# Storing the last batch chunk by chunk, and the end of the batch ahead of it by halves of pieces

**Trace summary.** One profiled execution on the slowest core, in us unless ns is written; L12 is line 12 of the kernel. 1 busy time (PEld: TensorE's weight loads), 2 busy tenths in 40 slices (PEclk: granted clock), 3 DMA queues, 4 the chain that ended last, 5 costly groups with the idle time before them and its releaser, 6 DMA issues.

```text
span 285.8 us, 4142 instructions
## 1 busy us (share of the span) xinstructions
PE 278.2 (97%) x1602; PEld 221.2 (77%) x1602; DVE 200.1 (70%) x214; ACT 110.3 (39%) x151; POOL 15.0 (5%) x46
## 2 busy tenths in 40 slices
PE   8999999999999999999999999999999999999990
PEld 5999999997766885888588668858885887688780
DVE  0052100077598999699789969996997899696892
ACT  0001201197785532734373355327342733540000
POOL 7600030000000000000000000000000000000000
PEclk9999999999999999999999999999999999999998
DMA  7999999999990067859958993998499579415596
GB/s 229 406 406 397 399 410 412 381 397 417 420 420 40 39 257 242 345 161 413 404 203 288 421 385 140 368 407 346 156 404 400 217 279 422 183 53 241 219 396 269
DMA packets 18439, 88.52 MB, mean 310 GB/s; under 512 B 2282, under 2 KB 4466, under 8 KB 10610
## 3 DMA queue, kind: packets, MB, share of 16 engines
q1 hardware_dynamic: 15264, 84.23, 75.1%
q10 hardware_dynamic: 3154, 4.01, 4.0%
HBM read 54.60 MB, written 33.55 MB: 308 GB/s over the span
## 4 chain that ended last, share of the span: by engine, by line
PE 97%; DVE 1%; DVEq 0%; issue 0%
PE bank_out L612 16%; PE bank_eh L716 11%; PE bank_eh L717 10%; PE bank_eh L718 10%; PE bank_eh L702 10%; PE bank_out L679 10%; PE bank_out L681 10%; PE bank_out L680 10%; PE bank_rl L612 3%; PE bank_eh L612 3%; PE bank_rl L648 1%; PE bank_eh L639 1%; PE bank_eh L728 1%; PE bank_rl L727 1%; PE bank_rl L735 1%; DVE x_ring L561 0%
## 5 line engine op out<-in xcount | busy, mean ns | idle before, releaser
L376 ACT ACTIVATE x_hi<-x_ring 128x1024 fp32r<-128x1024 f32 x64 | 67.3, 1061 | 54.2 <-PE bank_eh L718 53.8
L472 DVE TENSOR_TENSOR x_lo<-x_ring,x_hi 128x1024 fp32r<-128x1024 f32 x64 | 77.6, 1220 | 8.5 <-ACT x_hi L376 8.5
L561 DVE TENSOR_TENSOR x_ring<-bank_out,x_ring 128x1024 f32<-128x1024 f32 x60 | 73.1, 1218 | 2.7 <-PE bank_out L681 1.9
L716 PE MATMUL bank_eh<-x_hi,m_hi 128*128 128x512 f32 x128 | 50.7, 396 | 0.0
L717 PE MATMUL bank_eh<-x_lo,m_hi 128*128 128x512 f32 x128 | 49.9, 390 | 0.0
L718 PE MATMUL bank_eh<-x_hi,m_lo 128*128 128x512 f32 x128 | 49.8, 389 | 0.0
L679 PE MATMUL bank_out<-wh_hi,bw_hi 128*128 128x512 f32 x120 | 46.8, 390 | 0.0
L680 PE MATMUL bank_out<-wh_lo,bw_hi 128*128 128x512 f32 x120 | 46.7, 389 | 0.0
L681 PE MATMUL bank_out<-wh_hi,bw_lo 128*128 128x512 f32 x120 | 46.7, 389 | 0.0
L612 PE MATMUL bank_out<-pt,w_ring 128*128 128x136 f32 x288 | 34.5, 279 | 0.0
L612 PEld LDWEIGHTS bank_out<-pt,w_ring 128*128 128x128 f32 x288 | 33.9, 190 | 0.0
(11 more groups left out here) (89 smaller groups left out, 204.5 us busy)
## 6 DMA issues: line engine op xcount, KB each, us to landing
x_ring<-xT SPq DMA_DIRECT2D x32, 1024.0 KB, 7.7
outT<-x_ring SPq DMA_DIRECT2D x28, 1024.0 KB, 4.9
w_ring<-W SPq DMA_DIRECT2D x28, 512.0 KB, 10.9
outT<-x_ring SPq DMA_DIRECT2D x4, 512.0 KB, 4.3
w_ring<-W SPq DMA_DIRECT2D x6, 256.0 KB, 5.7
outT<-x_ring ACTq DMA_DIRECT2D x3, 512.0 KB, 4.7
x_ring<-loraB ACTq DMA_DIRECT2D x8, 128.0 KB, 10.2
la<-loraA ACTq DMA_DIRECT2D x8, 128.0 KB, 13.4
```

The lines of the kernel that those rows point to most:

```text
L376: act.activation(out, in_, ACT.Copy).then_inc(done, 1)
L472: dve.tensor_tensor(out, a, b, ALU.subtract).then_inc(done, 1)
L561: dve.tensor_tensor(x, out_bank(b, j)[:, :, :], x, ALU.add).then_inc(v_out, 1)
L716: mm(bank_h, m_hi[:, c, :], hi, start=(c == 0), stop=False)
```

**Starting point.**

| what | value |
|---|---|
| time, median of 3 (lowest to highest) | 287.5 us (287.3 to 287.58) |
| the profiled execution's own time, and its span | 287.64 us, 285.8 us |
| PE busy | 278.2 us (97%) |
| VectorE (DVE) busy | 200.1 us (70%) |
| ScalarE (ACT) busy | 110.3 us (39%) |
| DMA over the span | 88.52 MB, mean 310 GB/s |
| stores of the last batch | 7 of 512 KB, 2 of 256 KB |

**Task.**

```python
# x: (8, 512, 2048) f32; W: 2048x2048; 8 experts, R = 16
def L0_cond(x, adapter_mapping, W, b, lora_As, lora_Bs):      # SCALING = 2
    A, Bm = lora_As[adapter_mapping], lora_Bs[adapter_mapping]
    return einsum('bti,oi->bto', x, W) + b + einsum('btr,bro->bto', einsum('bti,bir->btr', x, A), Bm) * 2
def L0_ffn(y, route_w, A, Bw):                                # SCALING = 1
    topk_v, topk_idx = top_k(einsum('bsd,ed->bse', y, route_w), 1)
    route_weight = one_hot(topk_idx[..., 0], 8) * topk_v
    wh = route_weight[..., None] * einsum('bsd,erd->bser', y, A)
    return einsum('bser,eor->bso', wh, Bw)
out = x + L0_ffn(L0_cond(x, ...), route_w, A, Bw)
```

**Change tried.** The last two pieces of the batch ahead of the last are stored by pairs (512 KB), each as soon as that pair is added, from SyncE's queue. In the last batch VectorE adds chunk by chunk (16 adds instead of 7 + 2), TensorE signals every chunk, and every chunk is stored by itself (256 KB), even ones from ScalarE's queue and odd ones from SyncE's. The waits of TensorE for free banks are rewritten to the new count.

```diff
--- before.py
+++ after.py
@@ -240,13 +240,17 @@
                 return bank_out[j % 2]
             return (bank_eh, *bank_out, bank_rl)[j % 4]
 
-        def store_last(eng, c0, c1):
-
-            j = c0 // 2
-            k = NPIECES - NQ + 2 * T * j // PIECE
-            at = T * c0 % PIECE
-            eng.wait_ge(v_out, NP2 * (NB - 1) + (j + 1 if c1 - c0 == 2 else c1 - j))
-            eng.dma_start(outT[k, :, at:at + (c1 - c0) * T], x_ring[:, k % XRING, at:at + (c1 - c0) * T]).then_inc(d_last, 16)
+        def store_pair(eng, b, j):
+
+            k, at = NQ * b + 2 * T * j // PIECE, 2 * T * j % PIECE
+            eng.wait_ge(v_out, NP2 * b + j + 1)
+            eng.dma_start(outT[k, :, at:at + 2 * T], x_ring[:, k % XRING, at:at + 2 * T]).then_inc(d_last, 16)
+
+        def store_last(eng, c):
+
+            k, at = NQ * (NB - 1) + T * c // PIECE, T * c % PIECE
+            eng.wait_ge(v_out, NP2 * (NB - 1) + c + 1)
+            eng.dma_start(outT[k, :, at:at + T], x_ring[:, k % XRING, at:at + T]).then_inc(d_last, 16)
 
         block = ctx.enter_context(nc.Block())
 
@@ -297,17 +301,18 @@
             for k in range(NQ, XRING):
                 load_x(k)
             LAG = 2
-            LAST = NPIECES - NQ
+            LAST = NPIECES - NQ - NQ // 2
             for k in range(LAST):
                 store(k)
                 if k >= LAG and k - LAG + XRING < NPIECES:
                     load_x(k - LAG + XRING)
-            for j in range(0, NP2 - 1, 2):
-                store_last(sp, 2 * j, 2 * j + 2)
-            store_last(sp, C - 1, C)
+            for j in range(NP2 // 2, NP2):
+                store_pair(sp, NB - 2, j)
+            for c in range(1, C, 2):
+                store_last(sp, c)
             for s in range(XRING):
                 sp.wait_ge(d_out[s], 16 * len(range(s, LAST, XRING)))
-            sp.wait_ge(d_last, 16 * (NP2 + 1))
+            sp.wait_ge(d_last, 16 * (NP2 // 2 + C))
 
         @block.gpsimd
         def _(pool):
@@ -462,9 +467,8 @@
                 if b >= 2:
                     act.wait_ge(t_out, NP2 * (b - 1))
                 copy(wh_hi[b % 2][:, :], wh[:, :], a_wh)
-            for j in range(1, NP2 - 1, 2):
-                store_last(act, 2 * j, 2 * j + 2)
-            store_last(act, C - 2, C - 1)
+            for c in range(0, C, 2):
+                store_last(act, c)
 
         @block.vector
         def _(dve):
@@ -588,12 +592,10 @@
                 if b >= 1:
                     for j in range(NP2 - HELD[b] + 1, NP2):
                         add_x(b - 1, j)
-            for j in range(NP2 - 1):
-                add_x(NB - 1, j)
-            for i in range(2):
-                x = x_pair(NB - 1, NP2 - 1)[:, i, :]
-                dve.wait_ge(t_out, NP2 * NB - 1 + i + 1)
-                dve.tensor_tensor(x, out_bank(NB - 1, NP2 - 1)[:, i, :], x, ALU.add).then_inc(v_out, 1)
+            for c in range(C):
+                x = x_pair(NB - 1, c // 2)[:, c % 2, :]
+                dve.wait_ge(t_out, NP2 * (NB - 1) + c + 1)
+                dve.tensor_tensor(x, out_bank(NB - 1, c // 2)[:, c % 2, :], x, ALU.add).then_inc(v_out, 1)
 
         @block.tensor
         def _(pe):
@@ -667,7 +669,7 @@
                     pe.wait_ge(v_w, NB)
                     pe.wait_ge(v_ahead, NB)
                 else:
-                    pe.wait_ge(v_out, NP2 * b + j - (2 if j < 3 else 3))
+                    pe.wait_ge(v_out, NP2 * b + (j - 2 if j < 3 else 2 * j - 6))
                 if b == 0 and j == 0:
                     pe.wait_ge(v_bw, 1)
                 if j == 0:
@@ -679,7 +681,7 @@
                     mm(out, bw_hi[:, o], hi, start=True, stop=False)
                     mm(out, bw_hi[:, o], lo, start=False, stop=False)
                     last = mm(out, bw_lo[:, o], hi, start=False, stop=True)
-                    if i == 1 or (b == NB - 1 and j == NP2 - 1):
+                    if i == 1 or b == NB - 1:
                         last.then_inc(t_out, 1)
 
             pe.wait_ge(v_glo, 3)
```

**Outcome.** The edit hardly moved the run time (-0.33%).

| | before | after |
|---|---|---|
| time, median of 11 (lowest to highest) | 287.47 us (287.01 to 287.77) | 286.37 us (286.07 to 287.14) |
| ratio, 95% interval | | 0.9967 [0.9957, 0.9978] |
| profiled execution: own time, span | 287.64 us, 285.8 us | 286.11 us, 284.3 us |
| stores of the last batch | 7 of 512 KB, 2 of 256 KB | 16 of 256 KB |

A forecast was written before the change was run, and what follows sets the result against it. The prediction took the DMA engines, not TensorE, to bound the kernel from about 270 us. Flow ending near 282.4 instead of 283.4 us gains 1.0 us; less 0.1 us for seven more transfers, 0.9 us: 286.6 us, range 285.8 to 287.4 us.

The forecast's parts named there:

- pair 4: Batch ahead of the last: stored at 262.3 us instead of 266.6 us, its 0.52 MB takes 1.3 us out of the backlog.
- Pair 6: Batch ahead of the last: it starts about 1.2 us before pair 7 is added, which closes a part of a gap.
- the DMA engines bound the end: From about 270 us to the end, DMA engines, not TensorE, bind: busy 0.93 then 1.02, at 377 and 401 GB/s.
- the backlog: Transfers queued at the end: the last store, behind the add done at 280.3 us, needs 5.0 us to land.
- does not add to the sum: VectorE's last chunk add ends near 279.9 instead of 280.3 us; no gain counted, as the transfers end later.
- the chunk stores: Last batch's stores: pieces of 2 KB a partition in place of 4, with 0.2 us allowed for that.
- seven more transfers: Added transfers from the change's stores: 0.1 us taken off the gain, leaving 0.9 us.
- strongest case for no gain: Last batch: sixteen 256 KB transfers at 360 GB/s instead of 401 take 11.6 us, not 10.4; time 287.7 us; slower 0.08.
- the full flow: Data flowing near 400 GB/s at the end: it ends near 282.4 instead of 283.4 us, 1.0 us less.
- the trickle: Thin data flow behind the full flow until 284.8 us; noted in the kernel before, with no gain assigned.

**Why the prediction was right in its size, and where it was wrong.**

The measured time is 286.37 us, 0.95 us under before by the ratio (0.9967, interval 0.9957 to 0.9978); 286.6 us, 0.9 us less, was predicted.

**Main cause.** The end of this kernel was set by transfers that were queued, not by TensorE. Storing pair 4 of the batch ahead of the last as soon as it is added moves 0.52 MB into a time when the DMA engines are idle (0 GB/s before, from 263 us to 266.5 us). Made alone, with the last batch as before, storing that batch's end by halves of pieces took 1.0 us off (ratio 0.9966, interval 0.9954 to 0.9978): by the times, all of the measured gain. Pair 6 goes 1.2 us sooner by this too; it was not tried apart from pair 4. In the one profiled execution of each, the stretch from VectorE's product of the last batch's expert values with its weights (an event that the change leaves alone) to the end went from 21.8 to 21.3 us with it, and to 21.0 us with the whole change. The chunk adds and chunk stores made alone cost 0.3 us (1.0010, interval 1.0000 to 1.0019).

**Right: the DMA engines bound the end.** The prediction read this from a DMA share of 0.93 and then 1.02, from 401 GB/s, and from a last store that took 5.0 us to land. Where the last two pieces of the batch ahead of the last were not stored at all, the time fell by 0.8 us (0.9973), no more than with the stores by halves. So the halves took out all of the backlog that mattered. One reading was wrong in part: the prediction put the 5.0 us of the last store down to the backlog. With those pieces not stored it still took 4.5 us, and 4.6 us in the changed kernel. So only about 0.5 us of it was backlog, and 1.2 us had the other cause below. The Trainium skill (DMA: Bandwidth & Descriptors, Issuing engines are not separate DMA queues) says that transfers started by different engines run on the same 16 DMA engines and interleave; this agrees with the share, which was full before the change too (1.02 from 275 to 280 us), with two issuing queues in use.

**Wrong: "does not add to the sum".** The prediction saw that chunk adds let the last add end 0.4 us sooner (measured: from 16.3 to 15.9 us behind that product), and gave it nothing, as the transfers end later still. But once the backlog is drained the last batch's own pace counts: with the halves alone the DMA share fell to 0.96 at 383 GB/s, which is the 385 GB/s that TensorE offers. With chunk adds on top of the halves, and the stores still by pairs, the stretch from that product to the end was 20.7 us instead of 21.3 us, and by the ratios (0.9947 and 0.9966) the kernel was 0.5 us faster: 0.5 to 0.7 us that the sum left out, read from one execution each and from intervals that overlap slightly. The earlier add accounts for 0.4 us of it. Chunk adds with every store as before were not run. The step judged each gain against the queue of before, and not against the one that the first gain leaves.

**Wrong in size: the chunk stores.** 0.2 us was allowed for them, and 0.1 us for seven more transfers (there are nine: seven in the last batch and two for the halves; no run has their cost by itself). With the last batch stored by pairs again, and all else as in the change, the kernel took 0.9947 of before instead of 0.9967, and that stretch was 0.3 us shorter, 20.7 against 21.0 us. The ratios are 0.6 us apart, but with only 6 executions of the one and intervals that overlap; 0.3 to 0.6 us is the best reading of the size. The mechanism is plain in the traces: full engines moved 371 and 385 GB/s in pieces of 2 KB and 401 and 406 GB/s in pieces of 4 KB, with the same kernel around them. The prediction's strongest case for no gain, that the small stores move at 360 GB/s instead of 401, had the right mechanism, with a lower rate than what came.

**The two errors about cancel.** What the earlier adds give, the chunk stores take back, and the time is that of the halves alone. The forecast gain of 0.9 us meets the measured 0.95 us partly by that luck: the full flow, whose end the sum worked out, ended 0.5 us sooner and not 1.0 us (18.8 against 19.3 us behind the product).

**Not explained by the prediction: the trickle.** Behind the full flow data moves for another 1.4 to 1.6 us, in the end at about a sixteenth of the rate. The prediction read that from the GB/s and left it there. One DMA engine comes last, and the cause is an instruction transfer of 16 KB that holds it for 0.96 us in the middle of the full stretch. Both kernels have it, about 11 us behind the product, so the change neither brought nor removed it. Why the thin stretch is longer than 0.96 us is not shown. With some 115 more instructions on TensorE ahead of the tail, that transfer fell 11 us sooner, in a stretch where the DMA engines are in part idle, and the stretch from the product to the end went from 21.0 to 20.3 us in the changed kernel; in the kernel that leaves 2 MB unstored it went from 21.3 to 20.0 us, with the last store landing in 3.3 us instead of 4.5 us (there the transfer had taken 1.3 us). The Trainium skill (Advanced Engine Details and Errata, ISA Cache) gives an instruction cache with lines of 16 KB, 256 instructions each. The size of the transfer agrees, and so does its moving when instructions are added to TensorE.

**What to carry to other kernels.**

When the last store takes much longer to land than an unhindered one (here 5.0 us for 256 KB, while 512 KB landed in 2.6 us on idle engines), look for bytes that were ready earlier and could have gone while the DMA engines were idle; storing by halves ahead of the tail gave 1.0 us. Then look whether one engine alone is late, as the landing itself fell only to 4.6 us. Make the adds fine and keep the stores coarse: chunk adds with stores of 512 KB took 0.9947 of before, and with stores of 256 KB in 2 KB pieces 0.9967 (the intervals overlap; the rates, 401 and 406 against 371 and 385 GB/s, are clear). After each gain ask anew what limits, since a term that is hidden behind a backlog (the 0.4 us earlier add) counts once the backlog is gone.

**What the runs showed of the hardware that was not expected.**

- A single instruction transfer of 16 KB in a full stretch makes one DMA engine late to the end: with it out of the way the tail was 0.7 us shorter in the changed kernel, where it took 0.96 us, and 1.3 us in the one with less to store, where it took 1.3 us. More instructions on TensorE ahead of the tail, which do nothing, made the kernel faster (0.9928 against 0.9967 of before).
- Stores of 2 KB a partition cost about 88 ns a packet, those of 4 KB 162 ns: some 8% more for each byte, at full engines (371 against 402 GB/s from 273 to 277 us).
- The same 16 opening matmuls took 3.0 us in one profiled execution and 2.3 us in the other, in the same code, and moved all that followed by 0.7 us. Over the eight profiled executions VectorE's product of the last batch starts between 263.2 and 264.0 us. A difference of less than that is not to be read from two spans; it is read from a common event.
